# Starting the second normalization and the first gate products seven places earlier in a fixed issue order

## The diff under test

It alters six constants and one literal. For the first three blocks, the places of normalization, transposition and split move from 12, 11 and 8 behind the regular place to 5, 5 and 3 behind it. The three units of the first gate product move from places 99, 103, 107 to 92, 99, 106. VectorE's placing of the late keys moves from place 100 to 92, TensorE's transposition of them (with ScalarE's copy) from 106 to 98, and the product that sets a bank's bits from 108 to 104. The statistics of the blocks (`finish`, places 36, 61, 86, 111), the one-hots, the counts, the sums and the steps of the recurrence stay where they are.

```diff
-        PLACE_LATE_KEYS, TURN_LATE_KEYS = 100, 106
+        PLACE_LATE_KEYS, TURN_LATE_KEYS = 92, 98
...
-        FIRST_LATER = (12, 11, 8)
-        FIRST_GATES, FIRST_GATES_STEP, FIRST_TURN_LATER = 99, 4, 3
+        FIRST_LATER = (5, 5, 3)
+        FIRST_GATES, FIRST_GATES_STEP, FIRST_TURN_LATER = 92, 7, 3
...
-                if w == 108:
+                if w == 104:
                     pe.wait_ge(keys_ready, WIN_BATCHES)
                     pe.wait_ge(uv_hi, 6)
                     nc.tensor.matmul(ps_early[:, 0:2 * HH * CHUNKS], V16[:, 0, 0, 0:P],
```

## The computation

```
x = x + mean over edges into a node of (layernorm(x) @ W + b)[src]
xi, xc, xo = layernorm(x) @ U_i + b_i, ... U_c ..., ... U_o ...
for each node t in order:
    i, g, o = sigmoid(xi[t] + h @ V_i), tanh(xc[t] + h @ V_c), sigmoid(xo[t] + h @ V_o)
    c = h * c + i * g
    h = o * tanh(c)
out = x + h
```

## The kernel as it stood

| | |
|---|---|
| median of 3 timed runs | 462.25 us (461.82 to 463.45) |
| profiled execution's own time | 461.82 us |
| its span in the trace | 460.0 us |
| granted TensorE clock, mean | 0.984 of full speed |
| TensorE matmul busy | 414.0 us (90%) |
| VectorE busy | 349.6 us (76%) |
| ScalarE busy | 321.2 us (70%) |
| GpSimd busy | 179.6 us (39%) |
| the 10 us from 90 to 100 us | TensorE 8.03 busy, VectorE 9.72 |
| the 10 us from 100 to 110 us | TensorE 9.69 busy, VectorE 7.90 |

### Profiler output for the unedited kernel

How to read it: one execution, slowest core, us unless ns; L and a number is a source line. 1 busy time by engine, 2 the same in 40 slices (tenths; PEclk the granted TensorE clock), 3 DMA queues, 4 the chain that set the end, 5 groups by cost and what they waited for, 6 DMA issues and landing times.

```text
span 460.0 us, 15478 instructions
## 1 busy us (share of the span) xinstructions
PE 414.0 (90%) x6094; PEld 364.4 (79%) x6094; DVE 349.6 (76%) x1125; ACT 321.2 (70%) x903; POOL 179.6 (39%) x316
## 2 busy tenths in 40 slices
PE   2886998989999999999999999999888889999992
PEld 2565787868898998989898898887777778888882
DVE  4979888997897768787786833536577768888885
ACT  1575895567775767677775763564788888888881
POOL 6740310475555545574544533323122222322220
PEclk9899799999999999999999999999999999999998
DMA  6264001330100001000100000000100000110112
GB/s 187 69 160 130 1 2 60 104 104 18 47 12 1 1 1 58 2 1 1 57 3 2 1 29 30 0 3 11 48 3 4 4 4 4 59 38 26 60 59 64
DMA packets 9604, 16.91 MB, mean 37 GB/s; under 512 B 2006, under 2 KB 7451, under 8 KB 9526
## 3 DMA queue, kind: packets, MB, share of 16 engines
q1 hardware_dynamic: 8230, 14.60, 10.5%
q0 software_dynamic: 880, 0.86, 0.9%
q10 hardware_dynamic: 416, 0.39, 0.3%
HBM read 6.23 MB, written 9.61 MB: 34 GB/s over the span
## 4 chain that ended last, share of the span: by engine, by line
PE 42%; DVE 34%; ACT 11%; issue 7%; POOL 3%; DMA 2%; SPq 0%; DVEq 0%; ACTq 0%
PE bank L1237 9%; PE bank L1239 9%; PE bank L1321 9%; DVE hots L1684 6%; ACT tc L1094 6%; DVE h L1906 5%; DVE h L1943 5%; PE bank L1231 4%; DVE c_st L1901 4%; PE bank L1349 3%; PE bank L1271 3%; DMA x_sb<-in_x_dram 2%; DVE h_flat L1906 1%; ACT counts L929 1%; DVE ig L1895 1%
## 5 line engine op out<-in xcount | busy, mean ns | idle before, releaser
L1231 PE MATMUL bank<-hots 128*128 128x125 f16 x625 | 119.9, 223 | 2.1 <-DVE hots L1684 1.3
L1684 DVE TENSOR_TENSOR hots<-iota,kp 128x1024 f16<-128x1024 f16 x160 | 107.6, 702 | 7.7 <-PE bank L1231 7.2
L1429 PE MATMUL bank<-h,V 128*128 128x62 f16 (+1 forms) x2952 | 100.9, 192 | 13.1 <-DVE h L1906 8.5
L1429 PEld LDWEIGHTS bank<-h,V 128*128 128x128 f16 x2952 | 92.9, 97 | 24.3 <-issue 22.9
L1237 PE MATMUL bank<-h_flat,counts 125*128 125x257 f16 x375 | 96.6, 273 | 0.0
L1239 PE MATMUL bank<-h_flat,counts 125*128 125x256 f16 x375 | 95.8, 271 | 0.0
L819 POOL TENSOR_TENSOR hc<-h_flat,c_st 128x126 f32<-128x126 f32 x80 | 34.0, 425 | 95.1 <-DVE c_st L1901 84.9
L929 ACT ACTIVATE counts<-bank 125x500 f16<-125x500 f32 x96 | 55.8, 619 | 21.2 <-PE bank L1231 20.1
L1237 PE MATMUL bank<-h_flat,gx 125*128 125x257 f16 x250 | 68.2, 273 | 0.0
L1239 PE MATMUL bank<-h_flat,gx 125*128 125x256 f16 x250 | 67.4, 270 | 0.0
L1231 PEld LDWEIGHTS bank<-hots 128*128 128x128 f16 x625 | 57.1, 98 | 10.3 <-DVE hots L1684 2.3
(11 more groups left out here) (184 smaller groups left out, 784.6 us busy)
## 6 DMA issues: line engine op xcount, KB each, us to landing
h_dram<-h_flat SPq DMA_DIRECT2D x1, 3137.2 KB
x_dram<-x_sb SPq DMA_DIRECT2D x5, 625.0 KB
x_sb<-in_x_dram SPq DMA_DIRECT2D x5, 560.0 KB
out_dram<-x_sb SPq DMA_DIRECT2D x4, 560.0 KB
out_dram<-x_sb SPq DMA_DIRECT2D x1, 336.0 KB
x_sb<-in_x_dram SPq DMA_DIRECT2D x5, 65.0 KB
out_dram<-x_sb SPq DMA_DIRECT2D x4, 65.0 KB
gx<-in_L_gnn_weight_dram ACTq DMA_DIRECT2D x1, 256.0 KB, 3.8
```

The costliest lines, as they stand in the source:

```text
L1231: nc.tensor.matmul(ps_count[group % 3][:, pos * KEYS:(pos + 1) * KEYS], hots[:, ring, 0, g // 2, :, g % 2], hots[:, ring, 1, g // 2, 0:KEY ...
L1429: mm = nc.tensor.matmul(to[:, m % (2 * HH) * n:(m % (2 * HH) + 1) * n], V16[:, v_part, d, m * P:(m + 1) * P], h16[:, h_part, d, c0:c1], st ...
L1684: nc.vector.tensor_tensor(hots[:, k % RING, :, :, :, :].rearrange("p a h n g -> p (a h) n g"), iota[:, :, :].unsqueeze(1).to_broadcast(of) ...
```

## On the chip

| | before | after |
|---|---|---|
| median of the timed runs | 462.44 us (461.82 to 463.45, 4 runs) | 466.01 us (463.99 to 466.81, 4 runs) |
| profiled execution's own time | 461.82 us | 464.16 us |
| its span | 460.0 us | 462.3 us |
| granted TensorE clock, mean | 0.984 | 0.981 |
| TensorE matmul busy | 414.0 us | 414.4 us |

What follows compares the result with a forecast made beforehand. TensorE, nearly full, was taken to bound the kernel: waits of 4.2 to 4.9 us against 2.3 gave about +2 us, less a few tenths taken up later; forecast 464.0 us, range 462.2 to 465.6.

Steps and rivals of the forecast that it cites:

- Block 0's wait: TensorE waiting for block 0's normalized rows: about 1.7 us forecast, hardly less than the 1.97 us before.
- Block 1's wait: TensorE arriving at about 99.7 us, block 1's root ending near 101 us: some 1.5 us forecast instead of 0.31.
- The gate product's wait: TensorE at the first gate product, waiting for block 1's low part behind the keys' placement on VectorE: 1 to 1.7 us.
- Less a few tenths that later waits take up: Behind the stretch, later waits of TensorE were to absorb a few tenths of the about +2 us.
- VectorE's load: From 100 to 110 us, VectorE was claimed busier than TensorE, which was busy 9.7 of 10 us.
- The strongest way to the other side: GpSimd's roots quicker while VectorE idles, product and block 1 waits nearly vanishing, 1.97 us wait shrinking: 461.2 us; no separate chance.

## Review

### Why the direction was right and the size was wrong

The prediction said: nothing is removed, TensorE's list only waits in other places; 4.2 to 4.9 us of waiting stand against 2.3, so the kernel gets about 2 us slower, 464.0 us, at most 465.6. The kernel took 466.01 us against 462.44, and when both were run again 464.86 against 463.13.

**The main cause.** In VectorE's list the placing of the late keys (2.1 us) had been moved ahead of block 1's low half, for which TensorE's first gate product, itself moved seven places earlier, then stopped for 1.82 us after eight of its twelve matmuls. With these two operations of VectorE exchanged and nothing else, the wait was gone and the stretch around it (from TensorE's last wait for one-hots, at about 77 us, to its transposition of block 3, at about 120 us) took 42.45 instead of 44.42 us; before the change it took 41.61. That is 1.97 of the 2.81 us. It took both moves: with the gate products put back to their old places and the keys left early, nothing waited for the low half, but TensorE then waited 0.67 us for the keys themselves, and the stretch was 43.27 us. The Trainium skill, "PSUM — Partial Sum Buffer", section "Engine vs sequencer instructions", states that the queues of ScalarE, VectorE and GpSimd are strict FIFO; the trace agrees, the low half starting at 105.67 us behind the placement although its input was complete at 101.56 us.

**The rest, 0.82 us,** comes with the normalizations: with the blocks' normalizations, transpositions and splits alone moved the stretch grew by that much. It is made by block 0's move. Its normalization comes to the head of VectorE's list before GpSimd's root is ready, VectorE stands idle 0.80 us, and TensorE, which has gained only 0.32 us at block 0 (1.97 to 1.65), loses it at block 1 (0.31 to 1.44). With block 0 alone moved the stretch grew by 0.91 us, with block 1 alone by nothing (one trace each).

**Block 0's wait** was forecast at about 1.7 us and was 1.65. **Block 1's wait** was forecast at some 1.5 us and was 1.44; its root took 93.78 to 100.21 us, 6.4 us, where 6.8 had been taken over from before, and it started 1.22 us later in the stretch than before, where about 1 us had been put. Both steps held in their mechanism; that the second came out within 0.1 us is in part luck, as these two errors nearly cancel.

**The gate product's wait: the term that was mis-sized.** The mechanism was named: the keys' placement at place 92 stands ahead of the low half at 93. The size was put at 1 to 1.7 us without a time for when VectorE would get there; it was 1.82 us. Counted from the start of the stretch, the low half began 3.02 us later than before (28.55 against 25.53 us): about 2.0 us of that is the placement, and the 1.05 us that remain when the two operations are exchanged come with the earlier normalizations, for whose roots VectorE stands idle 0.80 and 0.64 us. The product began 1.16 us earlier. And a wait that did not exist before costs more than its idle time. Eight matmuls took 1.02 us from start to the end of the last one, while twelve take 1.46, or 0.11 us for each more; the eight alone thus fill 0.88 us of the list and the last one's tail, 0.14 us, is no longer covered by a successor (the profile's ends of matmuls are modelled, so this split is an estimate). The three waits after sum to 4.91 us against 2.28 before, 2.63 us more, and the stretch grew by 2.81: about that tail. A like 0.17 us stands over the wait of 0.67 us in the kernel with the gate products put back, where the stretch was 0.84 us longer than with the normalizations, transpositions and splits alone moved. The Trainium skill, "TensorE: Matmul & The Clock Gate", section "Step-by-step: what each phase is for", says that the drain of one matmul is hidden behind the next one, and that one standing alone can't hide it. By that rule every added stop costs a drain beyond its idle time; these two differences agree, but no run tested it by itself.

**"Less a few tenths that later waits take up"** was wrong. The next wait of TensorE, at block 3, is 0.26 us before and 0.27 after, and from there to the end of the span the kernels take 340.6 and 340.8 us. TensorE's list was as full behind the stretch as before, and the whole of the delay moved along with it.

**From the sum to the number.** The upper end of the terms, 4.9 us, was the right one, and the sum was then rounded down twice: to "about +2 us" and to 464.0, which is 1.75 us above the 462.25 it started from. The 1.06 us between that and the stretch's 2.81 are these: 0.47 us for the gate product's wait against the middle of its 1 to 1.7, 0.18 us for the tail, 0.52 us for the discount and the rounding, less 0.11 us that the waits of blocks 0 and 1 came out shorter. The range did not allow for what the time ahead of the stretch does from run to run. In the eight profiled executions of these kernels it ended between 77.12 and 80.22 us, with no relation to the edits in them (the changed kernel has 77.12 and 79.63), while from the end of the stretch to the end of the span all eight took 340.5 to 340.8 us. So the medians of the changed kernel stood 3.6 us above those of before in one comparison (4 runs) and 1.7 us in another (10 runs), while the stretch stood 2.81 and 2.80 us above. That the surplus over 2.8 us in the first of these is that scatter was not shown, since a trace of only one execution of those exists.

**VectorE's load** was misread: it was called fuller than TensorE's 9.7 of 10 us from 100 to 110 us, but was busy for 7.90 us there; its 9.72 us are from 90 to 100 us. No term of the sum used it.

**The strongest way to the other side,** with 461.2 us, had been that GpSimd's roots run quicker once VectorE idles. It did not come: block 1's root was 0.4 us shorter than before, but it started later, and block 0's root ran while VectorE was still busy with one-hots.

### What to carry to other kernels

In a fixed order of issue, compare for each consumer that is moved earlier what now stands ahead of its producer on the producer's engine; a group of operations of 2.1 us, placed one place ahead of the wanted one, cost 1.97 us. Moving a step earlier than its input can be ready gains little for it and can make everything behind it on that engine late: here 0.3 us was gained at the first block and 1.1 us lost at the second. Where an engine is full to the end, take its added waits in full, add the tail of the last operation ahead of each new stop (0.17 and 0.18 us here), and give no discount without a named later wait that shrinks; and when single executions scatter by more than the effect, measure between two events in the trace that every variant has.

### What the runs showed of the hardware that was not expected

The stretch repeated to 0.01 us in two executions of the same kernel (44.42 and 44.41 us), while the 77 to 80 us ahead of it scattered by 3.1 us over eight executions. The cause of that scatter was not looked for.

GpSimd's operations on 125 x 1 numbers do not have one duration. In the kernel after, the same operation (both multiply the same kind of 125 x 1 tiles) took 1.69 us from 97.97 us on, under two one-hots of VectorE that ended at 99.61 us, and it ended at 99.66 us; at 104.53 us, under the keys' placing, it took 0.34 us. The Trainium skill, "GPSIMD Engine Reference", section "Specifications", says that GpSimd's ways into SBUF are shared with VectorE and that instructions of VectorE in a two-port mode or with two SBUF inputs contend for them. The one-hots have two SBUF inputs and the 1.69 us row agrees. The 0.34 us row tells less: it began under an operation of the placing with one such input and ran on into one with two, from 104.66 us. No run isolated it.
